# Expert attention behind a recurrent layer: another order inside the cycle, and the output projection in two halves

## The edit

On TensorE the first transposes of n - 1 (rank 0) come before the wait for the masked product, and the second (rank 1) before the value projection rather than behind it. ScalarE does its eight exponentials with the first two copies behind the seventh and the eighth. VectorE masks the product right behind the maxima, and pieces of the recurrent layer and the router move to other places in the cycle. The transposed choices of the router go through the bank `ps_m` at the end of cycle 6, and their masks are made in cycle 7. The output projection does head groups 0 to 3 in cycle 2 and 4 to 7 in cycle 5, each half added to the output on VectorE in the cycle behind. The core of the diff:

```diff
 # GpSimd, summed(n, p, b)
-                        pool.wait_ge(s["out_ps"], b)
+                        pool.wait_ge(s["out_ps"], 2 * b - 1)
+                if p == PAIRS // 2 and not first:
+                    pool.wait_ge(s["out_ps"], 2 * b)
 # ScalarE, cycle
                 exp(n, p, 1, 0)
                 exp(n, p, 1, 1)
+                exp(n, p, 1, 2)
+                if exists(n - 1):
+                    to_sbuf(n - 1, 0, 0)
+                exp(n, p, 1, 3)
+                if exists(n - 1):
+                    to_sbuf(n - 1, 0, 1)
                 ...
-                if q2 is not None and p == 6:
-                    choices_t(q2)
-                if exists(n - 1):
-                    to_sbuf(n - 1, 0, 0)
-                    to_sbuf(n - 1, 0, 1)
                 if exists(n + 1):
                     k_evac(n + 1, (p + 1) % PAIRS)
-                exp(n, p, 1, 2)
-                exp(n, p, 1, 3)
                 if exists(n - 1):
                     to_sbuf(n - 1, 1, 0)
                     to_sbuf(n - 1, 1, 1)
                 ...
+                if q2 is not None and p == 6:
+                    choices_t(q2)
 # VectorE
-            def finished(b):
-                dve.wait_ge(s["out_ps"], b + 1)
+            def finished(b, part):
+                dve.wait_ge(s["out_ps"], 2 * b + 1 + part)
                 ...
 # VectorE, cycle
                 if p == 3 and exists(n - PAIRS):
-                    finished(b - 1)
+                    finished(b - 1, 0)
+                if p == 6 and exists(n - PAIRS):
+                    finished(b - 1, 1)
                 ...
-                if q2 is not None and p == 7:
-                    masks(q2)
                 maxes(n, p, 0)
                 maxes(n, p, 1)
+                if exists(n - 2):
+                    masked(n - 2, b if p >= 2 else b - 1)
                 ...
+                if q1 is not None and p == 2:
+                    forget_chunks(q1, 0)
                 if q1 is not None and p == 3:
-                    forget_chunks(q1, 2)
+                    scans(q1)
                 if q1 is not None and p == 4:
-                    scans(q1)
+                    denominators(q1)
+                    denominator_chunk(q1, 0)
                 ...
-                if q1 is not None and p == 7:
-                    denominator_chunks(q1, 2)
-                if exists(n - 2):
-                    masked(n - 2, b if p >= 2 else b - 1)
+                if q2 is not None and p == 7:
+                    masks(q2)
                 if exists(n + 1):
                     q_evac(n + 1, (p + 1) % PAIRS, b if p + 1 < PAIRS else b + 1)
                 ...
+                if q1 is not None and p == 5:
+                    denominator_chunk(q1, 2)
                 ...
                 if q1 is not None and p == 2:
-                    forget_chunks(q1, 0)
+                    forget_chunks(q1, 2)
                 ...
                 if q1 is not None and p == 4:
-                    denominators(q1)
+                    denominator_chunk(q1, 1)
                 ...
                 if q1 is not None and p == 6:
-                    denominator_chunks(q1, 0)
+                    denominator_chunk(q1, 3)
                     scan_c(q1)
 # TensorE
-            def project(b):
-                pe.wait_ge(s["gcur_ready"], b + 1)
-                for half in range(2):
-                    pe.matmul(... g_cur ..., ob_w ..., start=(half == 0), stop=False)
-                for p in range(PAIRS):
+            def project(b, part):
+                pairs = range(part * PAIRS // 2, (part + 1) * PAIRS // 2)
+                if part == 0:
+                    pe.wait_ge(s["gcur_ready"], b + 1)
+                    for half in range(2):
+                        pe.matmul(... g_cur ..., ob_w ..., start=(half == 0), stop=False)
+                pe.wait_ge(s["osum_ready"], PAIRS * b + pairs[-1] + 1)
+                for p in pairs:
                     ...
 # TensorE, cycle
                 scores(n, p)
                 if exists(n - 2):
                     values(n - 2, (p - 2) % PAIRS, n + 1)
+                if q2 is not None and p == 7:
+                    masks(q2)
+                    to_keys(n - 1, (p - 1) % PAIRS, 0)
                 if exists(n + 1):
                     ...
                     qk_proj((p + 1) % PAIRS)
+                if exists(n - 1) and not (q2 is not None and p == 7):
+                    to_keys(n - 1, (p - 1) % PAIRS, 0)
                 if exists(n - 2):
                     pe.wait_ge(s["om_ready"], n - 1)
                 ...
-                if q2 is not None and p == 6:
-                    choices_t(q2)
                 if exists(n - 1):
-                    to_keys(n - 1, (p - 1) % PAIRS, 0)
+                    to_keys(n - 1, (p - 1) % PAIRS, 1)
                 if exists(n + 1):
                     ...
                     v_proj((p + 1) % PAIRS)
-                if exists(n - 1):
-                    to_keys(n - 1, (p - 1) % PAIRS, 1)
                 ...
                 if p == 2 and exists(n - PAIRS):
-                    project(b - 1)
+                    project(b - 1, 0)
+                if p == 5 and exists(n - PAIRS):
+                    project(b - 1, 1)
                 ...
                 if q2 is not None and p == 6:
-                    masks(q2)
+                    choices_t(q2)
 # TensorE, the end
             to_keys(LAST, PAIRS - 1, 0)
             to_keys(LAST, PAIRS - 1, 1)
+            project(B - 1, 0)
             values(LAST, PAIRS - 1, LAST + 1)
-            project(B - 1)
+            pe.wait_ge(s["ya_ready"], B)
+            project(B - 1, 1)
```

## The computation

```python
x = x + recurrent(layernorm(x))                     # gates = xn @ W; three scans along time
xn = layernorm(x)
h = relu(layernorm(xn @ rW1.T + rb1) * ln_g + ln_b)
probs = softmax(h @ rW2.T + rb2)                    # over 8 experts
gates = the two largest of probs, normalised        # per token
for e in range(8):
    q, k, v = xn @ qW[e].T + qb[e], xn @ kW[e].T + kb[e], xn @ vW[e].T + vb[e]
    p = softmax(q_h @ k_h.T / sqrt(8))              # for each of 16 heads
    out += ((p @ v_h) joined over heads @ oW[e].T + ob[e]) * gates[..., e]
x = x + out
```

## Baseline

| what | value |
|---|---|
| median of three runs | 1226.25 us |
| profiled execution: its own time, and its span | 1227.08 us, 1225.3 us |
| busy share: PE (TensorE matmul), DVE (VectorE), ACT (ScalarE), POOL (GpSimd) | 89%, 73%, 71%, 57% |
| chain that ended last, by engine | PE 54%, DVE 28%, issue 15% |
| transposes (L835) waiting for the masked product (L628) | 57.8 us in 58 waits |
| router transposes (L753, L787) waiting for the masked product | 23.3 us and 20.7 us |
| ScalarE's exponentials (L362) waiting for the maxima (L611) | 174.9 us in 128 waits |
| value projection, four matmuls, in the chain | 0.45 us |
| granted TensorE clock, mean | 0.989 |

### Its profile

One profiled execution on the slowest core, in us unless ns is written; L12 is line 12 of the kernel. 1 busy time (PEld: TensorE's weight loads), 2 busy tenths in 40 slices (PEclk: granted clock), 3 DMA queues, 4 the chain that ended last, 5 costly groups with the idle time before them and its releaser, 6 DMA issues.

```text
span 1225.3 us, 25943 instructions
## 1 busy us (share of the span) xinstructions
PE 1085.0 (89%) x8144; PEld 817.0 (67%) x8144; DVE 889.5 (73%) x1956; ACT 867.2 (71%) x2965; POOL 694.0 (57%) x784
## 2 busy tenths in 40 slices
PE   3598989989899898989989899898998989899998
PEld 2376766767676676766767666676766767677776
DVE  5678687786868768777786877867677687776653
ACT  2387768677777777668677686767777776786875
POOL 1265466555556555556554655655565555565664
PEclk9699999999999999999999999999999999999999
DMA  4000000000000000000000000000000000000000
GB/s 170 0 2 1 6 1 0 4 0 4 0 0 4 0 4 0 4 0 0 4 0 4 0 0 4 0 4 0 4 0 0 4 0 4 0 1 6 1 6 5
DMA packets 9470, 7.68 MB, mean 6 GB/s; under 512 B 1880, under 2 KB 8160, under 8 KB 9440
## 3 DMA queue, kind: packets, MB, share of 16 engines
q1 hardware_dynamic: 9008, 7.04, 1.7%
q10 hardware_dynamic: 432, 0.26, 0.1%
HBM read 5.20 MB, written 2.10 MB: 6 GB/s over the span
## 4 chain that ended last, share of the span: by engine, by line
PE 54%; DVE 28%; issue 15%; POOL 1%; DVEq 1%; ACT 1%; DMA 0%; POOLq 0%; ACTq 0%
PE ps_t L835 20%; PE ps_s L823 12%; DVE negmax L611 9%; DVE o_m L628 5%; PE ps_v L812 5%; PE ps_m L862 5%; PE ps_v L847 4%; DVE rdn L494 2%; DVE run_n L480 2%; PE ps_m L806 1%; DVE eq L567 1%; DVE st L447 1%; PE ps_m L807 1%; PE ps_v L753 1%; PE ps_v L782 1%
## 5 line engine op out<-in xcount | busy, mean ns | idle before, releaser
L233 POOL TENSOR_TENSOR prob<-prob,fac 128x512 f32<-128x512 f32 x512 | 528.0, 1063 | 263.4 <-DVE fac L622 263.4
L362 ACT ACTIVATE prob<-ps_s,negmax 128x256 f32<-128x256 f32 x1024 | 474.0, 482 | 174.9 <-DVE negmax L611 174.9
L368 ACT ACTIVATE probT<-ps_t 128x512 f32<-128x512 f32 x512 | 282.0, 614 | 90.9 <-PE ps_t L835 88.9
L611 DVE TENSOR_REDUCE negmax<-ps_s 128x4 f32<-128x1024 f32 x256 | 301.4, 1218 | 50.0 <-PE ps_s L823 49.9
L835 PE MATMUL ps_t<-ident,prob 128*128 128x128 f32 x2048 | 282.5, 280 | 58.9 <-DVE o_m L628 57.8
L835 PEld LDWEIGHTS ps_t<-ident,prob 128*128 128x128 f32 x2048 | 221.9, 142 | 100.4 <-issue 74.1
L823 PE MATMUL ps_s<-k_m,q_m 64*128 64x256 f32 x2048 | 257.5, 391 | 0.3
L847 PE MATMUL ps_v<-probT,v_m 128*64 128x256 f32 x2048 | 249.5, 385 | 0.1
L362 ACT ACTIVATION_READ_ACCUMULATOR prob<-ps_s,negmax 128x1 f32 x1024 | 219.8, 215 | 0.0
L823 PEld LDWEIGHTS ps_s<-k_m,q_m 64*128 64x128 f32 x2048 | 188.8, 187 | 42.2 <-ACT prob L362 16.8
L847 PEld LDWEIGHTS ps_v<-probT,v_m 128*64 128x64 f32 x2048 | 135.6, 136 | 97.9 <-issue 42.1
(11 more groups left out here) (105 smaller groups left out, 895.4 us busy)
## 6 DMA issues: line engine op xcount, KB each, us to landing
out<-xs SPq DMA_DIRECT2D x16, 128.0 KB, 1.8
xs<-in_x SPq DMA_DIRECT2D x1, 768.0 KB, 10.5
q_w<-in_qW SPq DMA_DIRECT2D x1, 512.0 KB, 5.9
k_w<-in_kW SPq DMA_DIRECT2D x1, 512.0 KB, 6.8
v_w<-in_vW SPq DMA_DIRECT2D x1, 512.0 KB, 7.6
v_b<-in_vb SPq DMA_DIRECT2D x1, 512.0 KB, 8.4
o_w<-in_oW SPq DMA_DIRECT2D x1, 512.0 KB, 9.2
w_gates<-in_W ACTq DMA_DIRECT2D x1, 256.0 KB, 3.2
```

Of the source, the lines that this page charges most:

```text
L233: pool.tensor_tensor(pr, pr, bc(fac[:, u * 4 + 2 * h:u * 4 + 2 * h + 2], T), ALU.mult).then_inc(s["scaled_ready"], 1)
L362: act.activation(prob[u][:, c * T:(c + 1) * T], ps_s[r][:, c * T:(c + 1) * T], ACT.Exp, bias=negmax[:, u * 4 + c:u * 4 + c + 1], accum_out ...
L368: act.activation(probT[r][:, h * 512:(h + 1) * 512], ps_t[h][:, :], ACT.Copy).then_inc(s["pT_ready"], 1)
L611: dve.tensor_reduce(negmax[:, u * 4:u * 4 + 4], ps_s[r][:, :].rearrange("p (c k) -> p c k", c=4), AX.X, ALU.max, negate=True).then_inc(s[" ...
```

## Timing with the edit

Change in run time: +1.9%.

The changed kernel takes 1251.68 us (median of four runs, 1251.45 to 1252.96) against 1226.51 us for the kernel before on the same chip. The ratio is 1.0192, with a 95% interval of 1.0163 to 1.0222: 25 us slower, where 12 us had been forecast. The profiled execution took 1251.51 us, its span is 1249.6 us.

The account below looks back on a forecast made before the run. TensorE, running in order, was taken as the limit, its second transposes now behind ScalarE's late copies: +3 us over 14 sequences, about 10 us lost in the last two, about 2 us gained in the tail; 1238 us, range 1208 to 1262.

Parts of the forecast that it names:

- The step on the bare cycle: A cycle without router or recurrence work, bounded by TensorE before, would go from 7.20 to about 8.25 us.
- The step on the removed wait: In the cycle on TensorE, the first transposes go ahead of the wait for VectorE's masked product, taking it off.
- The term for the middle sequences: A middle sequence: 66.0 us of cycles, 6.6 of matmuls, 1.5 of delayed maxima, 74.1 us against 73.9.
- The step that failed most: First sequence: priced like the middle ones, as one of 14 sequences that together add 3 us.
- The last two sequences: The last two sequences of the kernel, with less to hide, would lose about 10 us.
- The end: The tail of the kernel, behind the last sequences, would gain about 2 us.
- The delays behind the late value eviction: In a middle sequence, VectorE work behind the later value eviction delays the maxima, about 1.5 us.
- The contrary case: VectorE's scattered chains cost more than counted, now wholly hidden: 2.5 us a sequence, about 1191 us; chance of faster 0.30.
- The halves of the projection: The output projection's two halves, 4.0 us of a middle sequence's matmuls, move work but save none.

## Review

### Why the prediction was right in the mechanism and wrong in the size

**The main cause: two copies that ScalarE makes too late.** In each cycle TensorE transposes probabilities in two groups of eight matmuls, and the second transposes need the PSUM banks that ScalarE empties by copying out the first. The change put these two copies behind the seventh and the eighth exponential of the cycle, and TensorE's second transposes, the value projection and the next scores wait for them in a row: 105.5 us in all, where such waits were 0.7 us before. With ScalarE's order alone undone in the changed kernel the time fell to 1185.63 us, 3.0% below the kernel before, where the change had ended 1.9% above it; a sequence in the middle of the kernel fell from 74.69 to 70.83 us. With that order alone put into the kernel before, the time rose to 1344.87 us, 10% up; part of that rise comes from router copies, which the same order puts behind the two, and from a lower TensorE clock (0.967 in the mean, against 0.989 in the profile of the kernel before). The place of the value projection, behind the second transposes, is the smaller second cause: with it moved ahead of them, and the copies still late, the changed kernel took 1224.51 us, 0.2% above the kernel before.

**The step on the bare cycle was right.** The prediction said that a cycle without router and recurrence work would go from 7.20 to about 8.25 us. It went to 8.32 us. The parts that the prediction gave for it, 7.2 us to the end of the second copy, 0.5 us of transposes and 0.45 us of value projection, make 8.15 us and not 8.25; the chain of such a cycle has 7.1 us to the end of the copy, 0.14 us before the transposes start, 0.63 and 0.45 us. The two causes were measured apart: ScalarE's old order gives 7.65 us (0.67 us less), the value projection ahead of the second transposes gives 7.88 us (0.44 us less), and the two savings make up the 1.12 us between 7.20 and 8.32 us to within 0.01 us.

**The step on the removed wait was right.** The prediction said that the first transposes would no longer wait for the masked product. That wait went from 57.8 to 0.8 us, and the 44.0 us that the router's transposes had waited for the same product went too. They were exchanged for the 105.5 us of waits for ScalarE's copies.

**What failed is the size of the terms of the sum.** The terms of the forecast (14 sequences at 0.2 us, the last two at 10 us together, the end at 2 us saved) add up to about 11 us; the two profiled spans differ by 24.3 us. Of the 13 us or so between them 4.2 lie in the first sequence, 4.1 in the end, 2.7 in the last two sequences, 2.0 in the 13 between and 0.4 in the start.

**The term for the middle sequences was mis-sized, but little.** Forecast was 0.2 us more per sequence. Measured was 74.69 against 73.94 us, 0.75 us more; the 0.07 us by which the bare cycle had been set too low makes 0.56 us of the difference in eight cycles. What comes on top of eight bare cycles was put at 8.1 us and measured 8.1. Over the 13 sequences behind the first it came to 4.6 us and not 9.8, since four of them had been 0.8 to 1.9 us longer in the kernel before than their neighbours, which no sequence of the changed kernel is.

**The step that failed most: the first sequence was counted as a middle one.** The prediction priced 14 sequences alike. The first went from 67.3 to 71.8 us, 4.4 more where 0.2 were forecast. With ScalarE's old order in the changed kernel it takes 66.7 us: the rest of the change is worth 0.6 us there, against 3.1 us in a middle sequence, while the late copies cost 5.1 us there, against 3.9. Its cycles were shorter in the kernel before, with no projection in them, so there was less for the change to hide.

**The last two sequences were a little worse than forecast**: 12.7 us instead of 10. In the last one the first seven cycles lost 7.8 us: 1.12 us in each of the five bare ones, and 2.2 us in cycles 2 and 5 together, which share the projection of the sequence before (18.4 to 20.7 us).

**The end had the wrong sign.** Forecast was 2 us saved, with no row or reason given. Measured was 2.1 us lost. TensorE's timeline at the end of the kernel before, and below it of the changed kernel:

```profile
1216.29 1.95 PE L847 MATMUL ps_v<-probT,v_m 128*64 128x256 f32 x16
1218.17 0.71 PE L856 MATMUL ps_m<-ob_w,g_cur 128*128 128x128 f32 x4
1218.71 3.74 PE L862 MATMUL ps_m<-o_w,o_sum 128*128 128x128 f32 x32
```

```profile
1238.79 0.61 PE L871 MATMUL ps_m<-ob_w,g_cur 128*128 128x128 f32 x4
1239.24 1.95 PE L876 MATMUL ps_m<-o_w,o_sum 128*128 128x128 f32 x16
1241.12 1.95 PE L859 MATMUL ps_v<-probT,v_m 128*64 128x256 f32 x16
1244.75 2.02 PE L876 MATMUL ps_m<-o_w,o_sum 128*128 128x128 f32 x16 [1.69 <-POOL o_sum L246]
```

Before, the projection began while VectorE and GpSimd finished the last head group (until 1219.78), and only its last matmuls needed that group, so it waited for nothing. The change put the first half ahead of the last value products, which delays them by 2.3 us (1238.79 to 1241.12), and then waits 1.69 us for the last head group before any of the four groups in the second half. With the projection whole again the end was 1.7 us shorter. The other 0.4 us are lost ahead of it: the last head group but one is masked 9.87 us behind the last scores, against 9.52 us before.

**The delays behind the late value eviction were as forecast in kind.** The prediction allowed 1.5 us a sequence for VectorE work that pushes back the maxima. VectorE's timeline of the changed kernel at the start of a cycle 1 shows it:

```profile
650.91 0.42 DVE L608 TENSOR_TENSOR v_m<-ps_v,v_b 128x256 f32<-128x256 f32 x1 [0.65 <-PE ps_v L824]
651.25 0.60 DVE L518 SCALAR_TENSOR_TENSOR h_tok<-h_tok,rms,scale_bc 128x128 f32<-128x128 f32 x2
...
652.80 2.36 DVE L614 TENSOR_REDUCE negmax<-ps_s 128x4 f32<-128x1024 f32 x2
```

The scores of this cycle began at 651.02, so the maxima start 1.78 us behind them, against 1.18 us in the bare cycle (1208.55 behind 1207.37). That 0.6 us and the 0.87 us of four matmuls behind the value projection are what cycle 1 has, at 9.78 us, over the 8.32 us of a bare cycle.

**The contrary case was partly real.** The prediction named, as the strongest way to a faster kernel, that VectorE's scattered chains (choices, gates, scans) had cost more than counted and would now be hidden. Cycle 6, with the gates, did fall from 9.52 to 8.54 us, and with ScalarE's old order as well to 7.86 us. With that order back, a middle sequence takes 70.83 us against 73.94 us before: this is what the rest of the change is worth, 3.1 us a sequence, and the late copies took it back and 0.75 us more. How much of it are the VectorE chains and how much the wait for the masked product, no run separates.

**The halves of the projection move work, as forecast, and save a little.** Cycle 2 lost 0.93 us and cycle 5 gained 0.99; whole again, a middle sequence is 0.81 us longer and the kernel takes 1260.42 us, 3.1% above the kernel before, since the second half covers VectorE's second choice of an expert. They are no cause of the loss but for the 1.7 us at the end.

### What to carry to other kernels

When a wait is taken off an engine that works in order, price the next wait in that cycle before counting the gain: here TensorE's transposes were freed of waits of 101.8 us for one product and ran into waits of 105.5 us for copies, because these had been put behind exponentials that TensorE was not waiting for. On an engine that works in order, what another engine needs next goes first, and what has slack goes behind it. Price the first and the last rounds of a loop by themselves: they hide less, and 19 of the 24 us lost here lay in the first sequence, the last two and the end.

### What the runs showed of the hardware that was not expected

TensorE's granted clock fell to half in a cycle with two short waits. In the kernel before with ScalarE's new order alone, cycle 4 of a middle sequence has two waits; TensorE's timeline, and then the stretches of that cycle (stretch in us, its length, TensorE busy time with instructions, granted clock, DMA share, GB/s):

```profile
660.24 0.33 PE L788 MATMUL ps_v<-ident,hr_b 128*128 128x128 f32 x1 [1.68 <-DVE o_m L629]
...
662.88 1.22 PE L813 MATMUL ps_v<-v_w,x_cur 128*128 128x128 f32 x4 [1.36 <-ACT hr_T L334]
```

```profile
659.00:662.00 3.00, 1.28 (x9) 1.00 0.00 0
662.00:665.00 3.00, 2.12 (x10) 0.54 0.00 0
665.00:668.00 3.00, 3.00 (x16) 0.50 0.00 0
```

Behind waits of 1.68 and 1.36 us the clock was at 0.50, which is 1.2 of 2.4 GHz, and the four matmuls of the value projection took 1.22 us instead of 0.61. The cycle took 12.35 us, against 8.94 us in the kernel before. The Trainium skill, "TensorE: Matmul & The Clock Gate", section "Part 1: The HAM clock gate (the "warmup" mystery)", states that the gate passes either the full or half the clock, by how busy TensorE has been; the 0.50 here agrees with it.

The kernel before shows that the length of a wait does not decide it alone. In four of its middle sequences TensorE waited 2.12 or 2.13 us for the masked product in cycle 4, against 1.22 us in the others. In two of the four, the seventh and the twelfth, the clock was 0.64 and 0.65 over the next 3 us, and the cycle took 11.4 us; in the other two, the second and the fourteenth, it stayed at 1.00 and the cycle took 9.9 us, against 8.94 in the rest. The stretches behind the wait in the seventh and in the fourteenth sequence:

```profile
530.00:533.00 3.00, 2.54 (x13) 0.64 0.00 0
...
1052.00:1055.00 3.00, 3.00 (x29) 1.00 0.00 0
```

So of the 2.4 us by which that cycle of the seventh sequence was longer, 0.9 were the longer wait and 1.5 came with the lower clock; the next cycle was 0.5 us shorter. What made the difference between the two pairs no run shows. A wait on TensorE that looks short can so cost twice, and does not always.
